# A graph layer with one attention head: weighted rows summed column by column, with a scalar of each partition, the residual first

## The diff under test

For t = 2 alone, `value` calls a new function `gathered_single`, and returns after it. The old first half of `gathered`, which ends with the normalised weights, becomes `weights` and is called by both. The new function adds the residual in the instruction that multiplies the own rows, and adds each gathered row in the instruction that multiplies it, one column (256 features) at a time, with the weight as a scalar of each partition.

```diff
-                    def gathered(v):
+                    def weights(v):
...
+                    def gathered_single(v):
+
+                        w = weight[v.w % 2]
+                        weights(v)
+                        x = res[v.r % RES]
+                        at_least(e, f"res_in{v.r % RES}", 16 * (v.r // RES + 1))
+                        for j in range(NB):
+                            o = own[v.b][:, j, 0:C]
+                            ins = stt(out=o, in0=o, scalar=w[:, j:j + 1], in1=x[:, j, :], op0=ALU.mult, op1=ALU.add)
+                            if j < NB - 1:
+                                go(ins)
+                        done(ins, "res_used")
+                        e.wait_ge(sem("res_used"), v.r + 1)
+                        settle()
+                        for k in range(v.levels):
+                            x = got[(v.job + k) % GOT]
+                            for j in range(NB):
+                                o = own[v.b][:, j, 0:C]
+                                at = (k + 1) * NB + j
+                                ins = stt(out=o, in0=x[:, j, 0:C], scalar=w[:, at:at + 1], in1=o, op0=ALU.mult, op1=ALU.add)
+                                if j < NB - 1:
+                                    go(ins)
+                            done(ins, "got_used")
+                            e.wait_ge(sem("got_used"), v.job + k + 1)
+                            settle()
+
+                    def gathered(v):
+
+                        H = HEADS[v.t]
+                        n = H * NB
+                        w = weight[v.w % 2]
+                        weights(v)
                         o = own[v.b][:, :, 0:C]
                         go(tt(heads_of(o, H), heads_of(o, H), col_of(w[:, 0:n], NB, H), ALU.mult))
...
+                        elif HEADS[v.t] == 1:
+                            gathered_single(v)
+                            return
                         else:
                             gathered(v)
```

## What the kernel has to compute

```python
def _gat(x, src, dst, W, a_src, a_dst, b, heads, ch, concat):
    n = x.shape[0]
    h = (x @ W).reshape(n, heads, ch)
    es = (h * a_src).sum(-1)
    ed = (h * a_dst).sum(-1)
    e = jax.nn.leaky_relu(es[src] + ed[dst], SLOPE)
    m = jax.ops.segment_max(e, dst, num_segments=n)
    w = jnp.exp(e - m[dst])
    den = jax.ops.segment_sum(w, dst, num_segments=n)
    alpha = w / den[dst]
    msg = h[src] * alpha[:, :, None]
    out = jax.ops.segment_sum(msg, dst, num_segments=n)
    ...
h = _gat(x, src, dst, W1, a1_src, a1_dst, b1, HEADS, HID, True)
h = jax.nn.relu(_layernorm(h, ln_g, ln_b))
out = _gat(h, src, dst, W2, a2_src, a2_dst, b2, 1, D_OUT, False)
...
x = _layernorm(x + _L1_gnn_ref(x, ...), axis=-1)
```

## Baseline

| what | value |
| --- | --- |
| time, median of 3 (lowest to highest) | 5134.42 us (5133.43 to 5135.31) |
| the profiled execution's time | 5137.13 us |
| its span | 5135.3 us |
| TensorE busy | 3590.0 us (70%) |
| VectorE (DVE) busy | 3208.8 us (62%) |
| GpSimd (POOL) busy | 3180.9 us (62%) |
| ScalarE (ACT) busy | 2412.2 us (47%) |
| mean HBM traffic | 165 GB/s |

### Its profile

How to read it: one execution, slowest core, us unless ns; L and a number is a source line. 1 busy time by engine, 2 the same in 40 slices (tenths; PEclk the granted TensorE clock), 3 DMA queues, 4 the chain that set the end, 5 groups by cost and what they waited for, 6 DMA issues and landing times.

```text
span 5135.3 us, 54264 instructions
## 1 busy us (share of the span) xinstructions
PE 3590.0 (70%) x18056; PEld 2975.8 (58%) x18056; DVE 3208.8 (62%) x5976; ACT 2412.2 (47%) x5027; POOL 3180.9 (62%) x2666
## 2 busy tenths in 40 slices
PE   5999999999963691768568766768755777243352
PEld 4888888888852571546456654656544656232241
DVE  5876523333311880677597587795866896945864
ACT  1333333333321571568467655566553566542443
POOL 3236776556774887078485484883555635876877
PEclk9999999999986896889789878889887888666676
DMA  4332335444542893466473686687694676555452
GB/s 116 115 112 96 113 109 147 146 146 139 140 119 51 303 304 81 143 175 190 94 209 131 160 325 169 181 304 186 232 257 143 194 271 145 186 180 103 159 149 107
DMA packets 293698, 850.93 MB, mean 166 GB/s; under 512 B 61472, under 2 KB 171206, under 8 KB 238886
## 3 DMA queue, kind: packets, MB, share of 16 engines
q1 hardware_dynamic: 158278, 550.97, 29.1%
q0 software_dynamic: 129088, 292.36, 26.2%
q10 hardware_dynamic: 6048, 4.07, 0.3%
HBM read 520.08 MB, written 327.12 MB: 165 GB/s over the span
## 4 chain that ended last, share of the span: by engine, by line
POOL 22%; DVE 20%; PE 13%; issue 8%; DMA 2%; ACT 2%; SPq 0%; POOLq 0%; ACTq 0%; DVEq 0%
POOL f_got L1076 7%; POOL f_lists_buf L1097 6%; PE f_psum L1441 5%; PE f_psum L1429 5%; POOL out L1087 4%; DVE f_stats L1263 4%; DVE f_got L1222 3%; DVE f_own L1225 3%; POOL out L1091 3%; DVE f_own L1219 2%; POOL f_lists_buf L1076 2%; PE f_psum L1418 1%; DVE f_own L1252 1%; DVE f_own L1250 1%; DMA f_got<-fast_rows,f_pos 1%
## 5 line engine op out<-in xcount | busy, mean ns | idle before, releaser
L1076 POOL DMA_INDIRECT f_got<-fast_rows,f_pos x936 | 1141.3, 1219 | 639.9 <-issue 281.5
L1429 PE MATMUL f_psum<-f_WG,f_xTs 128*128 128x264 f32 x2944 | 818.5, 411 | 358.4 <-ACT f_xTs L1366 305.3
L1441 PE MATMUL f_psum<-f_WG,f_xTs 128*128 128x256 f32 x2496 | 683.9, 407 | 286.5 <-ACT f_xTs L1366 191.7
L1429 PEld LDWEIGHTS f_psum<-f_WG,f_xTs 128*128 128x128 f32 x2944 | 535.1, 203 | 501.3 <-ACT f_xTs L1366 323.6
L880 PE MATMUL f_psum<-f_xT,f_W 128*128 128x256 f32 x3136 | 717.0, 382 | 1.3 <-ACT f_xT L822 1.3
L890 PE MATMUL f_psum<-f_W,f_hid 128*128 128x256 f32 x3136 | 710.5, 380 | 8.5 <-DVE f_z L739 8.5
L1441 PEld LDWEIGHTS f_psum<-f_WG,f_xTs 128*128 128x128 f32 x2496 | 458.3, 205 | 397.8 <-ACT f_xTs L1366 205.6
L890 PEld LDWEIGHTS f_psum<-f_W,f_hid 128*128 128x128 f32 x3136 | 597.0, 190 | 90.3 <-issue 8.9
L880 PEld LDWEIGHTS f_psum<-f_xT,f_W 128*128 128x128 f32 x3136 | 586.4, 192 | 74.7 <-ACT f_xT L822 1.7
L448 POOL DMA_INDIRECT f_xg<-x,f_perm x392 | 395.3, 1008 | 362.6 <-PE f_psum L871 217.3
L739 DVE COPY f_z<-f_psum 128x512 f32<-128x512 f32 x196 | 134.7, 689 | 727.6 <-PE f_psum L890 723.9
(11 more groups left out here) (250 smaller groups left out, 5924.2 us busy)
## 6 DMA issues: line engine op xcount, KB each, us to landing
f_res<-fast_x SPq DMA_DIRECT2D x118, 1024.0 KB
fast_rows<-f_row SPq DMA_DIRECT2D x92, 1056.0 KB, 5.4
f_own<-fast_rows SPq DMA_DIRECT2D x92, 1056.0 KB, 9.0
fast_x<-f_own SPq DMA_DIRECT2D x69, 1024.0 KB, 5.4
fast_x<-f_xg SPq DMA_DIRECT2D x49, 1024.0 KB, 6.7
fast_h<-f_z SPq DMA_DIRECT2D x49, 1024.0 KB, 4.3
f_iso<-fast_h SPq DMA_DIRECT2D x26, 1024.0 KB, 10.5
f_own<-fast_h SPq DMA_DIRECT2D x23, 1024.0 KB, 9.2
```

The costliest lines, as they stand in the source:

```text
L1076: landed(e.indirect_dma_start(got[n % GOT][:, j, :], None, rows_dram[v.t], by_index(pos[k][:, col:col + 1])), f"got_in{n % GOT}")
L1429: e.matmul(p[:, i * 512:i * 512 + RW], xT[n % 3][:, k, i * P:(i + 1) * P], WG[v.t + 1][:, k, :], start=(k == 0), stop=False)
L1441: e.matmul(p[:, at:at + C], xT[n % 3][:, k, i * P:(i + 1) * P], w, start=(k == 0), stop=False)
```

## Forecast, written ahead of the run

VectorE was taken to set the pace in the step with one head: 71 us of its time saved, 56 us at four fifths, less 8 us of DMA waits, leaves 48 us, so 5086 us, between 5062 and 5114.

## On the chip

Change in run time: -0.93%.

| kernel | median us (lowest to highest) | ratio to the kernel before, 95% interval |
| --- | --- | --- |
| before | 5135.31 (5133.43 to 5137.42) | 1 |
| the change | 5091.31 (5078.09 to 5105.88) | 0.9907 [0.9896, 0.9918] |
| the change, on another chip | 5079.33 (5077.11 to 5081.65) | 0.9891 [0.9875, 0.9908] |

A forecast was written before the change was run, and what follows sets the result against it.

The forecast's parts named there:

- VectorE bounds the step with one head, so its time is worth time: Step with one head, 2910 to 3490 us: VectorE busy 493 of 580 us, changed lines 35.6% of the chain, about 206 us.
- The price of a fused column: Own and gathered rows: eight fused instructions of 256 columns take 3.3 us, not 4.53, saving 1.2 us a pair, 71 us.
- Four fifths of it reach the end: Step with one head: the chain holds 206 of the pairs' 263 us, so 56 of the 71 us saved count.
- Some of it comes back as waits for DMA: Loads of own and gathered rows, DMA already busy for 76% of the stretch: 8 us return as waits, leaving 48 us.
- Two residual buffers might not cover the earlier need (the way to a slower kernel): Residual loads: 3 us of new waits in each of 23 groups, fused instructions at full duration, about 5165 us; slower 0.04.

## Looking back

### Why the prediction was right

- **VectorE bounds the step with one head, so its time is worth time: right.** The multiplies, adds and residual sums of that step were 36% of its chain of waits, and VectorE was busy for 493 of 580 us. With the change it is busy for 73.7 us less, and the kernel is 44 us faster (5135.31 to 5091.31 us); this shorter time on the engine that set the pace is the main cause. Each half of the change gave its part: with the gathered rows alone fused VectorE was 42.4 us less busy and the kernel some 39 us faster, with the own rows and the residual alone 27.9 and 16 us. The rival cause, GpSimd's faster gather issues (its busy time falls by 110.9 us), is ruled out as the main one: with the same passes cut into columns but not fused, GpSimd was 101.9 us less busy, VectorE 57.0 us more, and the kernel took 5218.72 us, 1.5% more than the kernel before on the same chip (5144.11 us). TensorE's granted clock is no rival either: in the step it was 0.86 of full speed against 0.83 (means between its two levels, 1.2 and 2.4 GHz), TensorE was 8.7 us less busy there, and VectorE's waits for it did not fall (19.0 us before, 22.5 us after).
- **The price of a fused column: right.** It was taken from a lone instruction of the same form (484 ns) less the overlap of 0.08 us seen between others: 0.40 us, and 3.3 us for eight. Measured: 479 ns, 0.40 us, 3.29 us. The saving of 1.2 us a pair, 71 us in all, was 1.24 and 72 us, and VectorE's busy time fell by 73.7.
- **Four fifths of it reach the end: right where no long wait came.** It was read from the share of the changed work that lay on the chain, 206 of 263 us, and gave 56 us. The change with GpSimd's late gathers held back, which had no long wait for a residual, gained 57.9 us in the step by its trace (58.1 against 0.2 ahead of it); the change as it is gained 44.4 us in one profile and 55.1 in another.
- **Some of it comes back as waits for DMA: right in kind, wrong in place and size.** The prediction had 8 us at the loads of own and gathered rows. There the waits of VectorE in the step were 25.3 us before and 18.3 us in the first profile of the change. What came back in that profile was a wait of 21.4 us for the residual of one group without neighbours, which the change doesn't touch; at the end of the step this execution was 13.5 us behind the one with the late gathers held back (gains of 44.4 and 57.9 us). The traces show this order of events: short passes let GpSimd issue gathers faster (over the 136 issues ahead of that point it was busy for 136.5 us in place of 171.7), so that the late gathers of the group with six gathered levels came 4 us ahead of the residual's load and not 5 us behind it; beside packets of GpSimd's queue of 0.4 to 0.6 us in the mean, a store of 1 KB packets ahead of the residual in its queue took 19 us in place of 4. In all eight profiles (before, the change twice, five variants) the long wait is there where these gathers lead by 3.8 us or more, and in no other. With the gathers held back the wait was 0 and the kernel took 5074.79 us; but the change run beside it took 5079.33 us, and its waits at that group and the next were 0.6 and 7.4 us. So the order as the cause of the long wait fits every profile, and isn't proven by an experiment that took the wait away. That the order falls now this way, now that, would also account for the runs of the change from 5078.09 to 5105.88 us, where those of before on the same chip stayed within 4 us; this is argued, since not every run has a profile, and on another chip the kernel before spread over 16 us by itself.
- **Two residual buffers might not cover the earlier need (the way to a slower kernel): it wasn't so.** The residual is needed earlier in each group with neighbours; all waits for it at those groups were 5.0 us together, in place of the 3 us for each of 23 groups, 69 us, that this rival wanted. With the residual fused first and the gathers left as they were, the kernel took 5127.60 us, 0.32% less than the kernel before on the same chip (5144.11 us).

The forecast of 5086 us was near because the large terms were sized from rows of the same form. That it came within 5 us of the median is in part luck: the 8 us given back stood for something that was a long wait at another place in one profiled execution (5091.31 us) and not there in another (5079.67 us), and the five runs behind the median lie between 5078 and 5106 us.

### What to carry to other kernels

Where the profile shows one engine setting the pace of a stretch (here 85% busy, and the changed lines 36% of the chain), fusing two passes into one can pay even if the fused form has to be cut into eight short instructions, here 3.29 us in place of 4.53: price it by the distance between starts, not by the duration of one. Cutting alone costs, here 0.5 us for a pass of 2.3 us. After such a gain compare the start of the same block of work in both traces, unit by unit: a loss at one place, here 21 us of 73, stands out at once, and it can lie at work that the change didn't touch, since the order of transfers can shift with it.

### What the runs showed of the hardware that was not expected

- GpSimd's issue of an indirect DMA takes 0.95 us, and 1.9 to 2.7 us when it starts during a VectorE pass over 2048 columns with both inputs in SBUF. The timeline of GpSimd in the kernel before, the first two during such passes, the third after them:

```profile
3040.25 2.02 POOL L1076 DMA_INDIRECT f_got<-fast_rows,f_pos  x1 [0.30 <-issue]
3042.57 2.02 POOL L1076 DMA_INDIRECT f_got<-fast_rows,f_pos  x1 [0.30 <-issue]
3044.90 0.94 POOL L1076 DMA_INDIRECT f_got<-fast_rows,f_pos  x1 [0.30 <-issue]
```

  The medians of gather issues that start during a kind of VectorE instruction, over all the traces: 2022 ns under the adds of 2048 columns, 1897 and 2657 ns under the multiplies of gathered and of own rows, 946 ns under the statistics (one input), 946 ns under the passes of 1024 columns with one input in PSUM, 1007 ns under the fused columns of 256. So short instructions hold an issue up little. The length isn't all: in the kernel's first part, gather issues (L448) that start during an add of 1024 columns with both inputs in SBUF have a median of 1113 ns and reach 1975, while none under the passes of 1024 columns with one input in PSUM takes over 987 ns. The Trainium skill, page "SBUF — State Buffer", section "Who interferes with whom", says that a VectorE instruction with two SBUF inputs contends with a GpSimd instruction that reads SBUF, and that one with at most one such input, outside the two-port modes, does not; the medians at 2048 columns, under the statistics and with an input in PSUM agree with that. The same section of the Trainium skill infers that such instructions don't hold up the writing of descriptors; for the issue of an indirect DMA the 2022 ns differ from that.
- A store in packets of 1 KB slows down beside long packets of another queue: 1024 of them were started in 4 us in the kernel before and in 19 us with the change. In the run with the passes cut into columns and not fused, in three slices of 5 us one after another, SyncE's queue started 143, 133 and 128 packets, nearly all of 1 KB, beside 133, 128 and 122 of GpSimd's, which lasted 552 to 623 ns in the mean. The Trainium skill, page "DMA: Bandwidth & Descriptors", section "Queues, rings and completion order", says that a DMA engine goes round its queues packet by packet, a packet being some 9 to 17 descriptors. The nearly equal counts in those three slices agree with turns; but the slice ahead of them has 366 beside 115 and one with the change 373 beside 106, and what the Trainium skill calls a packet there needn't be one of the profile's, so the rule isn't shown here.
